# When the expert weights are rounded: first nine attention turns in place of all sixteen

## What was changed

`HI_HALVES` and `LO_HALVES` give, for each turn, how many halves are rounded in the middle of the turn (after the key's squares are split) and at its end. ScalarE now makes the high parts in turns 0 to 5: 4, 4, 5, 1, 1, 1. VectorE makes the low parts in turns 0 to 8: 4, 4, 2 and then one in each of six. The instructions, their sizes and their number are as before.

```diff
--- before.py
+++ after.py
@@ -83,6 +83,8 @@
 QUICK = (0, 1, 14, 15, 16)
 GAPS = 5
 X_BANK, Y_BANK = 0, 6
+HI_HALVES = ((2, 2), (3, 1), (4, 1), (0, 1), (0, 1), (0, 1))
+LO_HALVES = ((2, 2), (3, 1), (1, 1)) + ((0, 1),) * 6
 GATE_BANKS, UP_BANKS = (1, 4), (2, 3)
 Q, K, QR, KR = range(4)
 HALF_BITS = 0x1FBD1DF5 + (1 << 22)
@@ -104,6 +106,15 @@
 def downs(j):
 
     return [b for b in (j - 2, j - 1) if 0 <= b < BLOCKS and j - b == 3 - halves(b)]
+
+
+def halves_of_turn(table, i):
+
+    if i >= len(table):
+        return (), ()
+    lo = sum(sum(part) for part in table[:i])
+    mid = lo + table[i][0]
+    return range(lo, mid), range(mid, mid + table[i][1])
 
 
 def load_counts():
@@ -652,6 +663,7 @@
         def _(act):
             def round_weights(n):
 
+                act.wait_ge(w13_in, 16)
                 e, cols = n // 2, slice((n % 2) * INNER, (n % 2 + 1) * INNER)
                 nc.scalar.activation(w13_hi[:, e, cols], w13_s[:, e, cols], ACT.Copy).then_inc(w13_h, 1)
 
@@ -697,6 +709,9 @@
                     nc.scalar.activation(k_sq[:, :], B[2][:, :], ACT.Square, bias=bk_s[:, :]).then_inc(ac_sq, 1)
                     act.wait_ge(ac_sq, 2 * a + 2)
                     nc.scalar.activation(k_sq_hi[:, :], k_sq[:, :], ACT.Copy).then_inc(ac_k2, 1)
+                if live(a):
+                    for half in halves_of_turn(HI_HALVES, i)[0]:
+                        round_weights(half)
                 if live(d):
                     exp_gaps(d)
                     rows_out(d)
@@ -722,8 +737,8 @@
                 if live(b):
                     attention_out(b)
                 if live(a):
-                    act.wait_ge(w13_in, 16)
-                    round_weights(i)
+                    for half in halves_of_turn(HI_HALVES, i)[1]:
+                        round_weights(half)
 
             turn(-1, 1)
 
@@ -990,6 +1005,13 @@
                         rows_now[:, c % 2, :, SLOT:SLOT + 2 * PAYLOAD].rearrange("p t (k c) -> p t k c", k=VISITS)[:, :, :, 0]
                         .bitcast(U32),
                         picked[:, :, :].rearrange("p t (k e) -> p t k e", k=VISITS), AX_X, ALU.add).then_inc(dv_slot, 1)
+
+            def low_weights(n):
+
+                e, cols = n // 2, slice((n % 2) * INNER, (n % 2 + 1) * INNER)
+                dve.wait_ge(w13_h, n + 1)
+                nc.vector.tensor_tensor(w13_lo[:, e, cols], w13_s[:, e, cols], w13_hi[:, e, cols].bitcast(F32),
+                                        ALU.subtract).then_inc(w13_l, 1)
 
             def turn(i, par):
                 n, a, b, c, d = i + 1, i, i - 1, i - 2, i - 3
@@ -1033,6 +1055,8 @@
                     dve.wait_ge(ac_k2, a + 1)
                     nc.vector.tensor_tensor(k_sq_lo[:, :], k_sq[:, :], k_sq_hi[:, :].bitcast(F32),
                                             ALU.subtract).then_inc(dv_k2, 1)
+                    for half in halves_of_turn(LO_HALVES, i)[0]:
+                        low_weights(half)
                 if tables:
                     early_step(6)
                 if live(b):
@@ -1052,10 +1076,8 @@
                 if tables:
                     early_step(9)
                 if live(a):
-                    e, cols = a // 2, slice((a % 2) * INNER, (a % 2 + 1) * INNER)
-                    dve.wait_ge(w13_h, a + 1)
-                    nc.vector.tensor_tensor(w13_lo[:, e, cols], w13_s[:, e, cols], w13_hi[:, e, cols].bitcast(F32),
-                                            ALU.subtract).then_inc(w13_l, 1)
+                    for half in halves_of_turn(LO_HALVES, i)[1]:
+                        low_weights(half)
 
 
             def early_step(n):
```

## The computation

```python
x = _layernorm(x + attention(x, Wq, bq, Wk, bk, Wv, bv, Wo, bo, R))
probs = softmax(einsum('bsh,eh->bse', x, router_w))
weights, indices = top_k(probs, 2)
h13 = einsum('bsh,ehi->bsei', x, w13)          # w13: 8 experts x 128 x 512
gate, up = split(h13, 2, axis=-1)
y = einsum('bseh,ehd->bsed', silu(gate) * up, w2)
x = _layernorm(x + weighted sum of y over the two chosen experts)
```

## Where the time went without the edit

| | |
|---|---|
| median of 3 runs | 427.98 us (426.56 to 429.19) |
| profiled execution | 428.47 us, span 426.7 us |
| TensorE matmul (PE) busy | 370.5 us, 87% |
| VectorE (DVE) busy | 323.4 us, 76% |
| ScalarE (ACT) busy | 306.3 us, 72% |
| GpSimd (POOL) busy | 231.6 us, 54% |
| 100 to 120 us (attention): PE, DVE, ACT busy | 19.01, 18.36, 16.50 us of 20 |
| granted TensorE clock, 100 to 120 us | 1.00 |

### One profiled run, no edit

How to read it: one execution, slowest core, us unless ns; L and a number is a source line. 1 busy time by engine, 2 the same in 40 slices (tenths; PEclk the granted TensorE clock), 3 DMA queues, 4 the chain that set the end, 5 groups by cost and what they waited for, 6 DMA issues and landing times.

```text
span 426.7 us, 9720 instructions
## 1 busy us (share of the span) xinstructions
PE 370.5 (87%) x2624; PEld 321.5 (75%) x2624; DVE 323.4 (76%) x1647; ACT 306.3 (72%) x682; POOL 231.6 (54%) x251
## 2 busy tenths in 40 slices
PE   3899999999999999778666999999799999999940
PEld 2678888887788877677666999877689999977730
DVE  3547999999999999877562865655489998998980
ACT  3477888887888878776753787465488999977740
POOL 5000555555555545556476676755503757777772
PEclk9999999999999999998896999999999999999975
DMA  7296411111111114003536456552734545553110
GB/s 291 85 320 216 116 52 57 53 50 52 51 52 51 51 51 115 28 27 102 151 99 185 135 138 171 155 139 80 203 97 127 150 137 152 150 152 101 38 49 2
DMA packets 39971, 47.26 MB, mean 111 GB/s; under 512 B 5667, under 2 KB 35238, under 8 KB 39664
## 3 DMA queue, kind: packets, MB, share of 16 engines
q1 hardware_dynamic: 32272, 28.80, 25.1%
q0 software_dynamic: 7648, 17.85, 11.9%
HBM read 26.18 MB, written 20.84 MB: 110 GB/s over the span
## 4 chain that ended last, share of the span: by engine, by line
PE 44%; DVE 30%; POOL 9%; ACT 7%; issue 6%; DMA 1%; POOLq 0%; ACTq 0%; DVEq 0%; SPq 0%
PE bank L1608 13%; PE bank L1446 12%; PE bank L1453 5%; POOL rstd L598 4%; PE bank L1430 3%; DVE stats L867 3%; POOL lower_rows L605 3%; DVE attn L965 3%; PE bank L1412 2%; PE bank L1593 2%; PE bank L1562 2%; DVE idx L939 2%; DVE zrec L962 2%; DVE k_sq_lo L1034 2%; ACT attnT L684 2%
## 5 line engine op out<-in xcount | busy, mean ns | idle before, releaser
L605 POOL DMA_INDIRECT lower_rows<-rows_now x64 | 68.5, 1071 | 59.5 <-ACT rows_now L668 44.2
L644 POOL DMA_INDIRECT out<-w_s,to_token x70 | 68.5, 979 | 44.3 <-ACT w_s L815 17.1
L625 POOL DMA_INDIRECT upper_rows<-blk_in x70 | 67.3, 961 | 37.7 <-DVE blk_in L1254 27.9
L749 ACT ACTIVATE silu_g<-bank 128x512 f32<-128x512 f32 (+1 forms) x88 | 44.5, 505 | 32.7 <-PE bank L1453 18.9
L1446 PE MATMUL bank<-blk_xT_hi,xT_hi 128*128 128x256 f32 x208 | 64.3, 309 | 0.0
L1608 PE MATMUL bank<-w_s,hidden 128*128 x416 | 59.9, 289 | 3.4 <-DVE w_s L1320 1.3
L1446 PE MATMUL bank<-blk_xT_hi,xT_lo 128*128 128x256 f32 x208 | 59.6, 286 | 0.0
L1446 PE MATMUL bank<-blk_xT_lo,xT_hi 128*128 128x256 f32 x208 | 59.5, 286 | 0.0
L1608 PEld LDWEIGHTS bank<-w_s,hidden 128*128 128x128 f32 x416 | 52.6, 199 | 8.6 <-issue 8.0
L1244 DVE TENSOR_TENSOR hidden<-silu_g,bank 128x512 f32<-128x512 f32 x52 | 35.7, 686 | 26.7 <-PE bank L1446 16.2
L661 ACT ACTIVATE blk_xT_hi<-bank 128x256 fp32r<-128x256 f32 (+1 forms) x88 | 29.5, 336 | 23.7 <-PE bank L1430 23.3
(11 more groups left out here) (270 smaller groups left out, 997.1 us busy)
## 6 DMA issues: line engine op xcount, KB each, us to landing
blk_in<-upper_rows SPq DMA_DIRECT2D x26, 260.0 KB, 3.2
x_in<-in_x SPq DMA_DIRECT2D x16, 256.0 KB
x_all<-in_x SPq DMA_DIRECT2D x16, 256.0 KB, 5.9
blk_in<-lower_rows SPq DMA_DIRECT2D x26, 132.0 KB, 2.7
blk_in<-upper_rows SPq DMA_DIRECT2D x18, 130.0 KB, 2.3
w_s<-in_w SPq DMA_DIRECT2D x1, 2048.0 KB, 9.6
upper_rows<-fill_upper SPq DMA_DIRECT2D x13, 130.0 KB, 4.3
blk_in<-lower_rows SPq DMA_DIRECT2D x18, 66.0 KB, 2.5
```

The source lines that it names most:

```text
L605: pool.indirect_dma_start(out=lower_rows[:, :], out_offset=bass.IndirectOffsetOnAxis(ap=rows_now[:, d % 2, t, SLOT_NOW:SLOT_NOW + 1].bitca ...
L625: pool.indirect_dma_start(out=upper_rows[:, :], out_offset=bass.IndirectOffsetOnAxis(ap=blk_in[:, s % RING, SLOT:SLOT + 1].bitcast(U32), a ...
L644: pool.indirect_dma_start(out=out_rows_v[:, :], out_offset=bass.IndirectOffsetOnAxis(ap=to_token[:, s:s + 1], axis=0), in_=out_rows[:, s % ...
L749: nc.scalar.activation(silu_g[:, p, 0:wide], B[GATE_BANKS[p]][:, 0:wide], ACT.Silu).then_inc(d_silu, 1)
```

## Measured

New time over old: 0.9877, so faster.

The changed kernel takes 422.28 us (median of 4 runs, 421.19 to 422.91) against 427.27 us (4 runs of the kernel before, 426.06 to 429.19): ratio 0.9877, 95% interval 0.9831 to 0.9922, so 5.0 us less. Its profiled execution took 422.91 us. The page has the same number of instructions and nearly the same busy time on TensorE, VectorE and ScalarE; only the span is shorter (before: 426.7 us). The last line shown is the chain of work that ended last, by engine; GpSimd had 9% of it before and VectorE 30%.

The account below looks back on a forecast made before the run. The prediction took a ring of waits through w_hi and w_lo to set each turn, with TensorE's 0.47 us idle capping the gain: 2.1 + 3.3 = 5.4 us, less 0.2, so 427.98 - 5.2 = 422.8 us, range 420.3 to 425.6.

Parts of the forecast that it names:

- the wait of VectorE for the weight half rounded in its own turn: Each turn from the third on: VectorE idle 0.35 us before w_lo until ScalarE's w_hi is done; the change removes it.
- TensorE's 0.47 us of idle time: TensorE's wait for attn each turn, taken as all a turn can give; turns 9 to 15: 7 x 0.47 = 3.3 us.
- The sum: Turns 3 to 8 give 2.1 us and turns 9 to 15 give 3.3 us, together 5.4 us, less 0.2 us.
- two pieces: Turns 3 to 8 lose only the wait, 0.35 us each; turns 9 to 15 wait and subtraction, 0.78 us, capped at 0.47.
- the 2.1 us foreseen: Turns 3 to 8 keep the subtraction and lose only the wait for w_hi: 6 x 0.35 = 2.1 us.
- The early roundings: Turns 1 and 2: three halves (1.23 us) and four (1.64 us) go into ScalarE's 1.48 and 2.50 us ahead of v_ext.
- The 0.2 us taken off for VectorE there: First three turns: allowance of 0.2 us for VectorE's added subtractions, which come just ahead of the attention division.
- move forward whole: Expert stage starts from the last turns' results, so it was expected to move forward whole: 427.98 - 5.2 = 422.8 us.

## Looking back

### Why the prediction was right, and where it was off

**The main cause is the wait of VectorE for the weight half rounded in its own turn, and the prediction named it.** The forecast was 422.8 us, 5.2 us less; measured were 422.28 us against 427.27 us, 5.0 us less. A turn is counted from one transpose of attn on TensorE to the next. In the kernel before each turn closed a ring of 10.21 us: transpose of attn on TensorE, attnT and the rounding w_hi on ScalarE, the subtraction w_lo on VectorE, statistics, the power rstd on GpSimd, and VectorE again up to attn. The kernel in which only that wait was taken away (the subtraction one turn late, all work kept) ran its thirteen later turns in 130.73 us instead of 133.97 us, 3.24 of the 4.13 us that the change takes off them. With a second rounding of 0.31 us put ahead of each w_hi in the kernel before, which lengthens that wait, they took 3.49 us more. The chain of waits over 44 to 142 us shows the old ring, first the kernel before (share by line):

```profile
by line: POOL rstd L598 14.4%; DVE attn L965 7.8%; DVE stats L867 7.3%; DVE idx L939 6.6%; DVE k_sq_lo L1034 6.2%; PE bank L1562 6.2%; DVE zrec L962 5.8%; ACT attnT L684 5.5%; issue 4.2%; DVE w_lo L1057 3.9%; DVE top L932 3.6%; DVE meanvar 
```

and the new one, in the changed kernel:

```profile
by line: issue 8.3%; DVE attn L980 7.8%; DVE resid L901 6.9%; ACT q_sq L705 6.8%; PE bank L1584 6.7%; DVE idx L954 6.6%; ACT q_sq_hi L707 6.5%; DVE k_sq_lo L1056 6.1%; DVE zrec L977 5.8%; PE bank L1434 5.1%; PE bank L1525 3.6%; DVE top L947
```

rstd (14.4%) and w_lo (3.9%) are gone from the chain; q_sq (6.8%) and q_sq_hi (6.5%) are on it.

**The step that was mis-sized is what a turn can give.** The prediction took TensorE's 0.47 us of idle time as the limit, 7 x 0.47 = 3.3 us for turns 9 to 15; they gave 1.40 + 1.01 = 2.41 us. In the steady turns a second ring takes over at 9.87 us, 0.34 us below the old one: transpose, projection on TensorE, q_sq and q_sq_hi on ScalarE, q_sq_lo on VectorE (the squares of the projected queries, and their high and low part). TensorE's own work isn't the limit yet: in turn 11 its weight load for the transpose still stood idle 0.21 us for attn. That the second ring sets the 9.87 us is read from the waits; no run shortened it. Relative to that transpose VectorE reaches the subtraction w_lo 0.43 us earlier than before (1.20 us after it in place of 1.63 us), but q_sq_lo, which has to wait for q_sq_hi, starts only 0.14 us earlier (3.29 us in place of 3.43 us), and attn 0.34 us earlier. The other 0.2 us come from rstd, which is ready sooner: VectorE's next step after it, shift, starts 1.43 us after q_sq_lo's start in place of 1.62 us.

**The sum told two pieces apart that hardly differ.** The prediction gave turns 3 to 8 0.35 us each for the wait, and turns 9 to 15 more because the subtraction leaves them too. Turns 3 to 8 gave 61.28 - 59.56 = 1.72 us of the 2.1 us foreseen; in turns 3 to 6 ScalarE still rounds a half, and they last 10.03, 10.03, 9.93 and 9.93 us. The subtraction itself is worth nothing in the steady turns: with it put back into every turn, turns 10 to 12 took 29.59 us, without it 29.62 us. Only in turn 14, where VectorE also works out tables for the expert stage, did it count: 10.52 us with it, 10.20 us without.

**The early roundings are free, as forecast.** Turns 1 and 2 hold seven halves in ScalarE's idle time ahead of v_ext (1.48 us shrank to 0.56 us, 2.50 us to 1.28 us), and turn 2 lasts 9.88 us after 9.86 us. The 0.2 us taken off for VectorE there measured 0.02 us.

**That the sum still met the time is in part chance.** The two traces differ by 5.5 us in span. The thirteen turns explain 4.13 us. Another 0.93 us was won by the end of turn 2, because TensorE's matmuls took up their faster pace earlier in turn 0 of that execution. The change doesn't set that: its first early rounding starts at 16.01 us, and the pace had risen by 15.76 us. Of three further kernels with the same order of work on TensorE, one had the early pace and two the late. The remaining 0.4 us came in the expert stage, where the lead over the kernel before wanders from 5.06 us at its first down product to 7.03 us at the sixth, to 4.86 us at the eighteenth and to 5.53 us at the last. The granted clock goes with part of this. It stood at 0.50, the 1.2 GHz level, from 195.3 to 198.6, 208.9 to 212.2 and 226.0 to 232.7 us in the kernel before, and from 179.6 to 183.0, 200.0 to 206.8 and 217.2 to 227.3 us in the changed one. Over the first of these in the kernel before, ahead of which TensorE had been busy 8.30 of 12.20 us, the lead grew from 5.59 to 6.95 us. So that stage didn't simply move forward whole, and what of its wandering belongs to the change stays open.

### What to carry to other kernels

When engines hand work round in every turn, look for the ring of waits that closes, not for the busiest engine: take out a wait by moving the producer a turn ahead, and the work itself may stay. The gain is the distance to the next ring, which can be less than the idle time of the engine that looks like the limit (here 0.34 us a turn, and not 0.47 us). A piece of work can be free in one turn and costly in the next, so count idle time ahead of each instruction before moving work there.

### What the runs showed of the hardware

**A VectorE subtraction with both inputs in SBUF lengthens a GpSimd power when it starts first.** (SBUF and PSUM are the core's two memories; the tiles named bank lie in PSUM.) rstd, 4 elements a partition, lasted 1.34 to 1.41 us where q_sq_lo had begun before it, 30 times in the five traces, and ended 0.90 to 0.91 us after q_sq_lo did. The other 50 times it lasted 1.04 to 1.05 us. The timeline of one turn of the kernel before:

```profile
114.97 0.69 DVE L1002 TENSOR_TENSOR q_sq_lo<-q_sq,q_sq_hi 128x512 fp32r<-128x512 f32 x1
...
115.15 1.41 POOL L598 TENSOR_TENSOR rstd<-var_eps,minus_half 128x4 f32<-128x4 f32 x1 [0.54 <-DVE var_eps L875]
...
116.59 0.16 DVE L896 SCALAR_TENSOR_TENSOR shift<-meanvar,rstd 128x4 f32<-128x4 f32 x1
```

and of one turn of the changed kernel:

```profile
91.92 1.04 POOL L609 TENSOR_TENSOR rstd<-var_eps,minus_half 128x4 f32<-128x4 f32 x1
92.04 0.69 DVE L1024 TENSOR_TENSOR q_sq_lo<-q_sq,q_sq_hi 128x512 fp32r<-128x512 f32 x1 [0.20 <-ACT q_sq_hi L707]
...
93.47 0.15 DVE L911 SCALAR_TENSOR_TENSOR shift<-meanvar,rstd 128x4 f32<-128x4 f32 x1
```

In the kernel before shift follows rstd by 0.03 us, so the longer rstd lay on the ring; in the changed kernel q_sq_lo begins after rstd, rstd is done early, and VectorE doesn't wait for it. The same pair appears elsewhere: in turn 14 of the changed kernel q_sq_lo began first, at 152.32 us, and rstd at 152.50 us took 1.41 us. A VectorE subtraction that reads one of its inputs from PSUM began 0.18 us ahead of an rstd in the kernel before and didn't lengthen it:

```profile
177.38 0.42 DVE L857 TENSOR_TENSOR blk_xT_lo<-bank,blk_xT_hi 128x256 fp32r<-128x256 f32 x1
...
177.56 1.04 POOL L598 TENSOR_TENSOR rstd<-var_eps,minus_half 128x4 f32<-128x4 f32 x1 [0.55 <-DVE var_eps L875]
```

The Trainium skill, page "SBUF — State Buffer", section "SBUF: two separate sides", says that a VectorE instruction with two SBUF inputs and a GpSimd instruction that reads SBUF lock each other out, and that whichever starts first goes on. The trace agrees for rstd (1.41 against 1.04 us); the other way round it doesn't show a block: q_sq_lo, starting 0.12 us after rstd, took 0.69 us as before. How much of the change's gain the lock alone makes, no run shows.

**TensorE's pace rises at different moments in executions that start alike.** The kernel before, matmuls of turn 0:

```profile
15.34 0.63 PE L1412 MATMUL bank<-xT_lo,proj_hi 128*128 128x512 f32 x1
15.77 0.67 PE L1521 MATMUL bank<-q_sq_hi,neg_half_sum 128*128 128x512 f32 x1
16.23 0.63 PE L1522 MATMUL bank<-q_sq_lo,neg_half_sum 128*128 128x512 f32 x1
```

The changed kernel at the same time:

```profile
15.34 0.58 PE L1434 MATMUL bank<-xT_lo,proj_hi 128*128 128x512 f32 x1
15.76 0.41 PE L1543 MATMUL bank<-q_sq_hi,neg_half_sum 128*128 128x512 f32 x1
16.00 0.40 PE L1544 MATMUL bank<-q_sq_lo,neg_half_sum 128*128 128x512 f32 x1
```
